# fp32 products over 192 features cut as 128 + 64 rows with paired halves, in a two-layer ViT tower

## The chip, the cores and the metric

The kernel runs on one core of a Trainium2 chip. The metric is the device time of one execution in microseconds (us). TensorE is called PE here and its weight loads PEld, VectorE is DVE, ScalarE is ACT, GpSimd is POOL and the SyncE DMA queue is SP.

## The reference, cut to what matters

Sixteen images become 36 patches each plus one class token, so 16 x 37 = 592 tokens of E = 192 features. Two layers follow, all in fp32 apart from one ternary part.

```python
h0 = tokens(x)                                   # layernorm, 768 -> 192, layernorm, cls, pos
x  = layernorm(h0)                               # layer 0, retention
q, k, v = silu(x @ Wq), silu(x @ Wk), silu(x @ Wv)
gate = sigmoid((x @ Wg1) @ Wg2)                  # 192 -> 16 -> 192, the low-rank gate
h1 = h0 + layernorm(((q k^T * decay) @ v * gate) @ Wo) ...
x  = rms_norm(...)                               # layer 0, grouped-query attention
q, k, v = rope(x @ w_qkv)                        # 12 query heads, 3 key and 3 value heads of 64
h  = softmax(q k^T, causal) @ v @ w_out + ...
p  = softmax(rms_norm(h) @ w_router)             # 16 experts, two per token
h2 = h1 + sum over the two experts of w * (silu(m @ gate_e) * (m @ up_e)) @ down_e
h2 = h2 + bitlinear attention(h2)                # layer 1, ternary weights, int8-like activations
x  = layernorm(h3)                               # layer 1, eight experts and a shared one, 192 -> 128 -> 192
s  = sigmoid(x @ gate_weight.T)                  # two of four groups, then two of eight experts
out = h3 + shared(x) + sum over experts of comb * (silu(x @ w1_e) * (x @ w3_e)) @ w2_e
```

A product over the 192 features is a contraction longer than the 128 rows of PE, so it is done as two accumulating matmuls.

## The kernel before, in words

Tokens are packed three images to a tile of 111 rows; six tiles make two groups of 333 columns (the second group has 259 live columns). Each engine has its own hand-written program, and semaphores order them. PSUM is a ring of four slots, each of two banks of 512 fp32 columns; `take` (line 311) waits until the slot's last user has released it. An fp32 matmul stands in the trace as two instructions (two passes), so a count of 24 is 12 matmuls. A transpose on PE is one instruction.

The places that the change touches follow in the order of time.

- **Columns.** `rows_to_columns` (line 351) turns a group's three tiles by six transposes, for each half of 96 features three, into one slot; then ACT's `columns` (1033, or 1056 and 1124 with a norm's weights) copies them to `x_t`, 96 partitions by two halves by 666 columns, and signals `x_t_ready` once.
- **Retention, lines 394 to 415.** For each group: three matmul units of q and k (402, each two banks by two halves of 96 rows), then v by `project_rows` (365), then the narrow gate (408: 192 to 16, padded to 96), a wait for ACT's copy of it (1045), and the wide gate (414: three matmuls over the padded 96 rows). ACT applies silu, copy and tanh in the same order. Then `energies` (423) begins, after v's silu.
- **Grouped-query attention, lines 477 to 488.** For each group four units of q and k (465), with the pair swap of the rope (474) behind them, then v (365). DVE's `h1_and_statistics` runs meanwhile.
- **First router, lines 573 to 577.** `project_rows` with 16 columns.
- **Sixteen experts in 19 blocks, `run_blocks` (626).** Not changed. It already cuts 192 as 128 + 64: line 645 does six matmuls over 128 rows, line 650 six over 64 rows in pairs, one on rows 0 to 63 and one on rows 64 to 127, which write different banks. The output product (661) and the transposes of the next block (634) use 128 rows.
- **Layer 1's experts, lines 782 to 807.** The shared expert's two sides are multiplied as soon as a group's columns are there (798); then the gate's logits (365, 8 columns); then for each expert `feed_up` (579) and, one expert behind, `feed_down` (589). `feed_up` takes a slot for the gate side, multiplies both groups and signals, then the same for the up side. ACT's `silu` (1161) and DVE's `hidden` (1598) release these two slots; `add_expert` (1607) releases those of `feed_down`. DVE chooses the experts between the logits and `hidden(1)` (lines 1750 to 1785).
- **Loads.** SP issues all weights (line 829 on) in one queue; the layer-1 weights `w13` (904) are loaded after the blocks.

## Time and profile before

| | us |
|---|---|
| median of 3 runs | 456.94 (456.88 to 457.56) |
| profiled execution | 457.24 |
| span from its first to its last instruction | 455.3 |
| PE busy | 355.1 (78%) |
| DVE busy | 238.6 (52%) |
| ACT busy | 117.9 (26%) |
| mean granted clock of PE | 0.846 of 2.4 GHz |

The span is what the views of the trace cover; 1.9 us of the profiled execution lie around it. Times within the trace count from the start of the span. A busy share is a mean over the whole span, so it does not tell which engine sets the pace of a stage.

### The profile page before, as it was taken

The page shows a single profiled execution, that of the slowest core. Times are in us where ns is not written, and L with a number is a line of the kernel's source. Part 1 is how long each engine was busy: PE and PEld are TensorE (multiplying, and loading weights), DVE is VectorE, ACT ScalarE, POOL GpSimd, SP SyncE. Part 2 cuts the span into 40 slices and gives each one's busy share as a digit, 9 for nine tenths or more (in the row PEclk, how much of TensorE's full clock was granted, in tenths as well). Part 3 has the DMA queues.
Part 4 walks back from the last instruction along what each step waited for, and adds up shares of the span by engine and source line. Part 5 has one row for each costly group of instructions (what it writes and reads, how often), then busy time and mean ns, then how long its engine had stood idle before and what let it go on. Part 6 is the DMA issues. An engine that isn't in the chain of part 4 may idle for free.

```text
span 455.3 us, 6744 instructions
## 1 busy us (share of the span) xinstructions
PE 355.1 (78%) x2515; PEld 280.6 (62%) x2515; DVE 238.6 (52%) x675; ACT 117.9 (26%) x340; POOL 87.4 (19%) x107
## 2 busy tenths in 40 slices
PE   5959975879979878841599999705798827999996
PEld 5936664746656546831499999604576614777774
DVE  1886067456365552457622222248688895264554
ACT  0143310112266661110232233102154401411000
POOL 0315002033410110030765542300000001000000
PEclk9969998679999997965599999955589965589999
DMA  8991000130000000550189993186000000000001
GB/s 273 316 244 42 0 3 1 39 116 2 1 0 2 1 1 1 183 190 0 49 246 345 305 302 120 38 190 135 0 1 2 1 0 1 1 0 1 0 2 40
DMA packets 24014, 36.40 MB, mean 80 GB/s; under 512 B 2940, under 2 KB 18764, under 8 KB 23980
## 3 DMA queue, kind: packets, MB, share of 16 engines
q1 hardware_dynamic: 22097, 31.55, 23.9%
q0 software_dynamic: 1824, 4.36, 3.0%
q8 instruction: 22, 0.36, 0.3%
q14 instruction: 13, 0.10, 0.1%
q10 hardware_dynamic: 58, 0.03, 0.0%
HBM read 32.92 MB, written 3.13 MB: 79 GB/s over the span
## 4 chain that ended last, share of the span: by engine, by line
PE 58%; DVE 21%; ACT 6%; DMA 5%; issue 5%; SPq 3%; POOL 1%; POOLq 0%; DVEq 0%
PE slot L585 8%; PE slot L645 6%; PE slot L661 5%; PE slot L465 5%; ACT area_e L1084 4%; PE slot L596 4%; DVE nmax L1407 4%; PE slot L650 4%; PE slot L402 4%; PE slot L365 4%; DMA wg_sb<-wg 3%; PE slot L548 3%; SPq L812 3%; PE slot L474 2%; PE slot L798 2%
## 5 line engine op out<-in xcount | busy, mean ns | idle before, releaser
L918 POOL TENSOR_TENSOR rstd<-var_eps,half_neg 111x3 f32<-111x3 f32 x20 | 17.3, 867 | 180.6 <-DVE var_eps L1258 89.5
L1581 DVE TENSOR_TENSOR area_c<-area_c,slot 128x384 f32<-128x384 f32 x19 | 10.5, 554 | 49.8 <-ACT area_c L1152 49.8
L585 PE MATMUL slot<-x_t,area_a 96*128 96x259 f32 (+1 forms) x128 | 36.5, 440 | 0.0
L585 PEld LDWEIGHTS slot<-x_t,area_a 96*128 96x128 f32 x128 | 25.1, 202 | 10.3 <-issue 3.2
L1084 ACT ACTIVATE area_e<-slot,nmax 111x111 f32<-111x111 f32 x72 | 24.3, 361 | 14.4 <-DVE nmax L1407 14.4
L997 POOL DMA_INDIRECT area_c<-xs_dram,area_d x19 | 21.3, 1123 | 24.9 <-issue 24.9
L1007 POOL DMA_INDIRECT ys_dram<-area_c,area_d x19 | 18.7, 985 | 31.5 <-DVE area_c L1588 31.2
L465 PE MATMUL slot<-x_t,wqk_sb 96*128 96x333 f32 x64 | 21.4, 487 | 4.1 <-DVE z L1267 3.1
L1603 DVE TENSOR_TENSOR area_c<-area_c,slot 128x333 f32<-128x333 f32 (+1 forms) x18 | 7.5, 460 | 30.8 <-PE slot L585 22.1
L692 PE MATMUL slot<-ident_bf,xn 111*96 111x111 bf16 x24 | 3.2, 305 | 25.1 <-DVE xn L1641 25.1
L1407 DVE TENSOR_REDUCE nmax<-slot 111x6 f32<-111x666 f32 x24 | 19.9, 833 | 5.0 <-PE slot L727 2.6
L596 PE MATMUL slot<-area_b,area_c 128*111 128x192 f32 (+1 forms) x108 | 20.1, 329 | 0.0
L465 PEld LDWEIGHTS slot<-x_t,wqk_sb 96*128 96x128 f32 x64 | 13.2, 209 | 11.2 <-DVE z L1267 3.6
L1140 ACT ACTIVATE area_c<-slot,norm_wide_sb 128x128 f32<-128x128 f32 x38 | 11.9, 364 | 30.9 <-PE slot L634 30.9
L1438 DVE TENSOR_TENSOR area_b<-slot,area_d 128x333 f32<-128x333 f32 x12 | 6.1, 505 | 25.7 <-ACT area_d L1095 15.9
L692 PEld LDWEIGHTS slot<-ident_bf,xn 111*96 111x96 bf16 x24 | 2.4, 193 | 26.1 <-DVE xn L1641 25.9
L402 PE MATMUL slot<-x_t,wqk_sb 96*128 96x333 f32 x48 | 17.1, 522 | 1.6 <-ACT x_t L1035 1.6
L645 PE MATMUL slot<-area_c,area_e 128*128 128x128 f32 x144 | 18.0, 275 | 0.0
L1334 DVE TENSOR_TENSOR area_e<-slot,decay 111x666 f32<-111x666 f32 x12 | 9.5, 843 | 16.2 <-PE slot L423 16.2
L596 PEld LDWEIGHTS slot<-area_b,area_c 128*111 128x111 f32 (+1 forms) x108 | 16.1, 165 | 3.1 <-issue 2.5
L1167 ACT ACTIVATE area_c<-slot 128x333 f32<-128x333 f32 (+1 forms) x18 | 6.5, 415 | 42.7 <-PE slot L585 41.8
L1152 ACT ACTIVATE area_c<-slot 128x384 f32<-128x384 f32 x19 | 9.3, 491 | 31.9 <-PE slot L650 31.9
(252 smaller groups left out, 796.6 us busy)
## 6 DMA issues: line engine op xcount, KB each, us to landing
area_e<-w_gate_up SPq DMA_DIRECT2D x12, 576.0 KB, 6.2
area_a<-w_gate_up SPq DMA_DIRECT2D x7, 576.0 KB, 5.6
area_e<-w_down SPq DMA_DIRECT2D x12, 288.0 KB, 4.9
area_a<-patches SPq DMA_DIRECT2D x6, 336.0 KB, 9.5
area_a<-w_down SPq DMA_DIRECT2D x7, 288.0 KB, 4.6
area_b<-patch_cols SPq DMA_DIRECT2D x2, 999.0 KB, 8.5
area_a<-w SPq DMA_DIRECT2D x2, 864.0 KB, 12.2
area_c<-ys_dram SPq DMA_DIRECT2D x4, 252.0 KB, 4.7
```

What stands on the lines that cost most here:

```text
L365: last = mm(by_tile(slot, w.shape[2])[:, i, :], lhs[:, c, tile_cols(t)], w[:, c, :], start=(c == 0), stop=(c == 1))
L402: last = mm(slot[:, b, 0:COLS], wqk1_sb[:, c, b, m, :], x_t[:, c, gcols(g)], start=(c == 0), stop=(c == 1))
L465: last = mm(slot[:, b, 0:COLS], wqk2_sb[:, c, 2 * u + b, :], x_t[:, c, gcols(g)], start=(c == 0), stop=(c == 1))
L585: last = mm(slot[:, g, 0:live_cols(g)], w(c, part), columns[:, c, gcols(g, live_cols(g))], start=(c == 0), stop=(c == 1))
L596: last = mm(by_tile(slot, rows=rows)[:, i, :], hid[:, n % 2, c, t * ROWS:t * ROWS + rows], down[:, c, :], start=(c == 0), stop=(c == piece ...
L645: mm(slot[:, side, m * BLOCK:(m + 1) * BLOCK], up_wide[n % HELD][:, at:at + 128], xb_t[:, n % 2, 0, :], start=(m == 0), stop=False, skip_g ...
L650: last = mm(slot[:, side, m * BLOCK:(m + 1) * BLOCK], up_tall[n % HELD][half, m * 128:(m + 1) * 128], xb_t[half, n % 2, 1, :], start=False ...
L661: last = mm(slot[:, 0, 0:E], hid_t[:, n % 2, c, :], down_w[n % HELD][:, c, :], start=(c == 0), stop=(c == 2))
L997: nc.gpsimd.indirect_dma_start(xb[:, n % XB, :], None, xs_dram, bass.IndirectOffsetOnAxis(ap=source_u[:, n:n + 1], axis=0)).then_inc(S[f"b ...
L1007: nc.gpsimd.indirect_dma_start(ys_dram, bass.IndirectOffsetOnAxis(ap=dest_u[:, n:n + 1], axis=0), yb[:, n % YB, :], None).then_inc(S[f"blo ...
L1084: last = fn(p_buf[:, (TILES + t) % PB, at, :], src[0:ROWS, b, i * ROWS:(i + 1) * ROWS], ACT.Exp, bias=nmax[:, t, at:at + 1], accum_out=rsu ...
L1407: return v.tensor_reduce(dst, src, AX.X, ALU.max, negate=True)
```

## The change

Each product over 192 features outside the ternary layer and the 16 experts is cut into 128 rows and 64 rows instead of 96 and 96. `x_t` becomes 128 partitions: its first plane holds features 0 to 127, its second plane features 128 to 191 twice, on partitions 0 to 63 and 64 to 127. Weights are laid out to match, and two products that share an input run their 64-row halves on the two halves of the partitions, one behind the other, into different banks. `columns` is now one copy of the 128 features, which signals, and two copies of the 64 features, which signal together. The products over tiles go to a new `project_split`: three matmuls over 128 rows, then a pair over 64 rows and a single one. The narrow gate moves ahead of q and k, its copy moves ahead of the silus on ACT, and the wide gate runs as three matmuls of 32 rows on three row groups. `feed_up` takes both slots at once and multiplies the 128-row part of both sides and groups before the 64-row part. Weight loads become fewer and contiguous.

```diff
             def rows_to_columns(src, g, key, ready, *freed_by):
                 slot = take(pe, key, *freed_by)
-                for c in range(2):
+                for c, rows in enumerate((128, KT)):
                     for i, t in enumerate(group_tiles(g)):
-                        last = tr(slot[0:KH, c, i * ROWS:(i + 1) * ROWS], src[:, t, c * KH:(c + 1) * KH],
+                        last = tr(slot[0:rows, c, i * ROWS:(i + 1) * ROWS], src[:, t, c * 128:c * 128 + rows],
                                   ident[0:ROWS, 0:ROWS])
-                last.then_inc(S[ready], 1)
+                    last.then_inc(S[ready], 1)
...
+            def project_split(lhs, w, g, key, ready, *freed_by):
+                slot = take(pe, key, *freed_by)
+                tiles = by_tile(slot, w.shape[2])
+                for i, t in enumerate(group_tiles(g)):
+                    mm(tiles[:, i, :], lhs[:, 0, tile_cols(t)], w[:, 0, :], start=(i % 2 == 0), stop=False,
+                       skip_group_check=True)
+                for i, side in ((0, half(0)), (2, half(1)), (1, half(0))):
+                    last = mm(tiles[:, i, :], lhs[side, 1, tile_cols(g * GROUP + i)], w[side, 1, :], start=False, stop=True,
+                              skip_group_check=True)
+                last.then_inc(S[ready], 1)
...
-                rows_to_columns(xn, g, ("x0_t", g), "x_turned", ("x_t_ready", g + 1))
-                pe.wait_ge(S["x_t_ready"], g + 1)
+                rows_to_columns(xn, g, ("x0_t", g), "x_turned", ("x_t_ready", 2 * g + 2))
+                slot = take(pe, ("g1", g), ("g1_copied", g + 1))
+                pe.wait_ge(S["x_t_ready"], 2 * g + 1)
+                mm(slot[0:KH, 0, 0:COLS], wg1_sb[:, 0, :], x_t[:, 0, gcols(g)], start=True, stop=False)
+                pe.wait_ge(S["x_t_ready"], 2 * g + 2)
+                mm(slot[0:KH, 0, 0:COLS], wg1_sb[half(0), 1, :], x_t[half(0), 1, gcols(g)], start=False,
+                   stop=True).then_inc(S["g1_done"], 1)
                 for m in range(3):
                     slot = take(pe, ("qk1", g, m), ("qk1_silu", 3 * g + m + 1))
                     for b in range(2):
-                        for c in range(2):
-                            last = mm(slot[:, b, 0:COLS], wqk1_sb[:, c, b, m, :], x_t[:, c, gcols(g)],
-                                      start=(c == 0), stop=(c == 1))
+                        mm(slot[:, b, 0:COLS], wqk1_wide[:, b, m, :], x_t[:, 0, gcols(g)], start=True, stop=False)
+                    for b in range(2):
+                        last = mm(slot[:, b, 0:COLS], wqk1_tall[half(b), m, :], x_t[half(b), 1, gcols(g)], start=False,
+                                  stop=True)
                     last.then_inc(S["qk1_done"], 1)
-                project_rows(x_t, wv1_sb, g, ("v1", g), "v1_done", ("v1_silu", g + 1))
-                slot = take(pe, ("g1", g), ("g1_copied", g + 1))
-                for c in range(2):
-                    last = mm(slot[0:KH, 0, 0:COLS], wg1_sb[:, c, :], x_t[:, c, gcols(g)], start=(c == 0), stop=(c == 1))
-                last.then_inc(S["g1_done"], 1)
+                project_split(x_t, wv1_sb, g, ("v1", g), "v1_done", ("v1_silu", g + 1))
                 pe.wait_ge(S["g1_copied"], g + 1)
-                for u, parts in enumerate(((0, 1), (2,))):
...
+                gates = [take(pe, ("gate1", g, u), ("gate1_tanh", 2 * g + u + 1)) for u in range(2)]
+                for m in range(3):
+                    r = 32 * m
+                    last = mm(gates[m // 2][:, m % 2, 0:COLS], wg2_sb[r:r + 32, :], g1_t[r:r + 32, gcols(g)], start=True,
+                              stop=True)
+                    if m:
+                        last.then_inc(S["gate1_done"], 1)
...
             def project_qk2(g, u):
...
+                    mm(slot[:, b, 0:COLS], wqk2_wide[:, 2 * u + b, :], x_t[:, 0, gcols(g)], start=True, stop=False)
+                if u == 0:
+                    pe.wait_ge(S["x_t_ready"], 4 + 2 * g + 2)
+                for b in range(2):
+                    last = mm(slot[:, b, 0:COLS], wqk2_tall[half(b), u, :], x_t[half(b), 1, gcols(g)], start=False, stop=True)
...
+            def up_wide_pass(slots, e, g):
+                for side in range(2):
+                    mm(slots[side][:, g, 0:live_cols(g)], w13_wide[:, e, side * FF1:(side + 1) * FF1],
+                       x_t[:, 0, gcols(g, live_cols(g))], start=True, stop=False)
+
+            def up_tall_pass(slots, e, g):
+                for side in range(2):
+                    last = mm(slots[side][:, g, 0:live_cols(g)], w13_tall[half(side), e, :],
+                              x_t[half(side), 1, gcols(g, live_cols(g))], start=False, stop=True)
+                    if g == GROUPS - 1:
+                        last.then_inc(S["ff_up"], 1)
+
+            def take_up(n):
+                return [take(pe, ("ff", n, side), ("ff_hidden" if side else "ff_silu", n + 1)) for side in range(2)]
+
+            def feed_up(n, e):
+                slots = take_up(n)
+                for g in range(GROUPS):
+                    up_wide_pass(slots, e, g)
+                for g in range(GROUPS):
+                    up_tall_pass(slots, e, g)
...
-            for c in range(2):
-                load(w13_sb[:, c], w13.rearrange("e (c p) n -> c p e n", p=KH)[c], "w_ff1_loaded")
+            load(w13_all[:], w13, "w_ff1_loaded")
...
+            def columns(key, n, g, dst, ready, norm=None):
+                slot = slot_of[key]
+                scale = (1.0, 1.0) if norm is None else (nwide_sb[:, norm, 0:1], nwide_sb[0:KT, norm, 1:2])
+                act.wait_ge(S["x_turned"], 2 * n - 1)
+                fn(dst[:, 0, gcols(g)], slot[:, 0, 0:COLS], ACT.Copy, scale=scale[0]).then_inc(S[ready], 1)
+                act.wait_ge(S["x_turned"], 2 * n)
+                for side in range(2):
+                    last = fn(dst[KT * side:KT * side + KT, 1, gcols(g)], slot[0:KT, 1, 0:COLS], ACT.Copy, scale=scale[1])
+                last.then_inc(S[ready], 1)
```

The shared expert, the two routers and both v products change in the same way, and the first router waits for both signals of its columns.

## Rows read from the trace of the kernel before

**Rows 1.** The page's slices: forty equal parts of the span, in tenths.

```profile
PEclk9969998679999997965599999955589965589999
GB/s 273 316 244 42 0 3 1 39 116 2 1 0 2 1 1 1 183 190 0 49 246 345 305 302 120 38 190 135 0 1 2 1 0 1 1 0 1 0 2 40
```

**Rows 2.** The page's chain that ended last, shares of the span by engine.

```profile
PE 58%; DVE 21%; ACT 6%; DMA 5%; issue 5%; SPq 3%; POOL 1%; POOLq 0%; DVEq 0%
```

**Rows 3.** Timeline of PE in one block: start, length, instructions merged by line.

```profile
241.75 1.50 PE L645 MATMUL slot<-area_c,area_e 128*128 128x128 f32 x12
243.19 0.94 PE L650 MATMUL slot<-area_c,area_e 64*128 64x128 f32 x12
244.06 1.24 PE L661 MATMUL slot<-area_e,area_c 128*128 128x192 f32 x6
```

**Rows 4.** Source view of line 645: ns of one instruction, minimum, median, maximum.

```profile
L645 PE MATMUL slot<-area_c,area_a x84: 273/275/422, 222.8 to 289.6; 128*128 128x128 f32 x84
```

**Rows 5.** Timeline of PE in the first block, at the lower clock.

```profile
222.80 2.77 PE L645 MATMUL slot<-area_c,area_a 128*128 128x128 f32 x12
225.49 1.65 PE L650 MATMUL slot<-area_c,area_a 64*128 64x128 f32 x12
```

**Rows 6.** Timeline of PE in the retention projections; idle before in brackets.

```profile
27.36 1.35 PE L356 MATMUL slot<-consts_sb,xn 111*96 111x111 f32 x6 [4.68 <-DMA wg_sb<-wg]
29.52 10.12 PE L402 MATMUL slot<-x_t,wqk_sb 96*128 96x333 f32 x24 [0.81 <-ACT x_t L1035]
41.42 1.28 PE L408 MATMUL slot<-x_t,wg_sb 96*96 96x333 f32 x4
43.24 1.95 PE L414 MATMUL slot<-area_d,wg_sb 96*128 96x333 f32 x6 [0.54 <-ACT area_d L1045]
45.03 0.74 PE L356 MATMUL slot<-consts_sb,xn 111*96 111x111 f32 x6
...
59.05 1.73 PE L423 MATMUL slot<-area_c 32*111 32x111 f32 x48
```

**Rows 7.** Timeline of ACT and DVE in the same stage.

```profile
28.75 0.72 ACT L1035 ACTIVATE x_t<-slot 96x666 f32<-96x666 f32 x1 [2.62 <-PE slot L356]
...
42.74 0.45 ACT L1045 ACTIVATE area_d<-slot 96x333 f32<-96x333 f32 x1 [0.47 <-PE slot L408]
44.67 1.07 ACT L1049 ACTIVATE area_a<-slot 128x666 f32<-128x666 f32 x2 [1.48 <-PE slot L414]
...
41.28 0.96 DVE L1267 TENSOR_SCALAR xn<-h,mean_var,rstd 111x192 f32<-111x192 f32 x3 [0.97 <-POOL rstd L918]
```

**Rows 8.** Timeline of PE in the grouped-query projections, third unit and second group.

```profile
97.19 4.72 PE L465 MATMUL slot<-x_t,wqk_sb 96*128 96x333 f32 x8 [3.05 <-DVE z L1267]
...
112.26 4.75 PE L465 MATMUL slot<-x_t,wqk_sb 96*128 96x333 f32 x16 [1.05 <-ACT x_t L1057]
```

**Rows 9.** Timeline of PE before and in layer 1's experts.

```profile
381.44 4.78 PE L798 MATMUL slot<-x_t,area_a 96*128 96x333 f32 x8 [0.90 <-ACT x_t L1035]
...
388.14 3.82 PE L798 MATMUL slot<-x_t,area_a 96*128 96x259 f32 x8 [0.81 <-ACT x_t L1035]
391.76 4.51 PE L365 MATMUL slot<-wr_sb,x_t 96*111 96x8 f32 x24
...
404.82 4.26 PE L585 MATMUL slot<-x_t,area_a 96*128 96x333 f32 x16
408.92 2.24 PE L596 MATMUL slot<-area_b,area_c 128*111 128x192 f32 x12
```

**Rows 10.** Timeline of ACT and DVE in the same stage.

```profile
407.12 0.73 ACT L1167 ACTIVATE area_c<-slot 128x333 f32<-128x333 f32 x2 [5.94 <-PE slot L585]
...
396.60 0.21 DVE L1753 TENSOR_TENSOR rt<-lg,gate_bias_sb 111x48 f32<-111x48 f32 x1 [3.69 <-ACT lg L1217]
...
403.84 0.84 DVE L1603 TENSOR_TENSOR area_c<-area_c,slot 128x333 f32<-128x333 f32 x2
...
409.19 0.83 DVE L1603 TENSOR_TENSOR area_c<-area_c,slot 128x333 f32<-128x333 f32 x2 [2.93 <-PE slot L585]
```

More of the change, by code:

```diff
@@ L574, in _ @@
                 pe.wait_ge(S["x_normed"], 4 + g + 1)
-                rows_to_columns(xr, g, ("m_t", g), "x_turned", ("m_t_ready", g + 1))
-                pe.wait_ge(S["m_t_ready"], g + 1)
-                project_rows(m_t, wr0_sb, g, ("logits0", g), "logits0_done", ("logits0_copied", g + 1))
-            def feed_up(n, w, columns):
-                for part in range(2):
-                    slot = take(pe, ("ff", n, part), ("ff_silu" if part == 0 else "ff_hidden", n + 1))
-                    for c in range(2):
-                        for g in range(GROUPS):
-                            last = mm(slot[:, g, 0:live_cols(g)], w(c, part), columns[:, c, gcols(g, live_cols(g))],
-                                      start=(c == 0), stop=(c == 1))
-                    last.then_inc(S["ff_up"], 1)
+                rows_to_columns(xr, g, ("m_t", g), "x_turned", ("m_t_ready", 2 * g + 2))
+                pe.wait_ge(S["m_t_ready"], 2 * g + 2)
+                project_split(m_t, wr0_sb, g, ("logits0", g), "logits0_done", ("logits0_copied", g + 1))
+            def up_wide_pass(slots, e, g):
[16 more added lines that the diff above has]
+                    up_tall_pass(slots, e, g)
             def feed_down(n, down, pieces, hidden_after):
@@ L791, in _ @@
                 pe.wait_ge(S["x_normed"], 6 + g + 1)
-                rows_to_columns(xn, g, ("x4_t", g), "x_turned", ("x_t_ready", 4 + g + 1))
+                rows_to_columns(xn, g, ("x4_t", g), "x_turned", ("x_t_ready", 8 + 2 * g + 2))
                 if not shared:
-                    shared = [take(pe, ("ff", 0, part), ("ff_silu" if part == 0 else "ff_hidden", 1)) for part in range(2)]
-                pe.wait_ge(S["x_t_ready"], 4 + g + 1)
-                for part in range(2):
-                    for c in range(2):
-                        last = mm(shared[part][:, g, 0:live_cols(g)], w13(0)(c, part), x_t[:, c, gcols(g, live_cols(g))],
-                                  start=(c == 0), stop=(c == 1))
-                    if g == GROUPS - 1:
-                        last.then_inc(S["ff_up"], 1)
+                    shared = take_up(0)
+                pe.wait_ge(S["x_t_ready"], 8 + 2 * g + 1)
+                up_wide_pass(shared, order[0], g)
+                pe.wait_ge(S["x_t_ready"], 8 + 2 * g + 2)
+                up_tall_pass(shared, order[0], g)
             for g in range(GROUPS):
-                project_rows(x_t, wr1_sb, g, ("logits1", g), "logits1_done", ("logits1_sigmoid", g + 1))
+                project_split(x_t, wr1_sb, g, ("logits1", g), "logits1_done", ("logits1_sigmoid", g + 1))
             for n in range(1, EXPERTS1 + 2):
                 if n <= EXPERTS1:
-                    feed_up(n, w13(n), x_t)
+                    feed_up(n, order[n])
                 feed_down(n - 1, w2_sb[:, order[n - 1]].unsqueeze(1), 1, n)
@@ L1050, in _ @@
                        scale=0.5).then_inc(S["gate1_tanh"], 1)
-            act.wait_ge(S["norm_cols_loaded"], 32)
+            act.wait_ge(S["norm_cols_loaded"], 16)
             for g in range(GROUPS):
-                act.wait_ge(S["x_turned"], 2 + g + 1)
-                for c in range(2):
-                    last = fn(x_t[:, c, gcols(g)], slot_of[("x1_t", g)][0:KH, c, 0:COLS], ACT.Copy,
-                              scale=ncol_sb[:, c, 0:1])
-                last.then_inc(S["x_t_ready"], 1)
+                columns(("x1_t", g), 2 + g + 1, g, x_t, "x_t_ready", norm=0)
                 for u in range(4):
@@ L1122, in _ @@
                 last.then_inc(S["rows_doubled"], 1)
-                act.wait_ge(S["x_turned"], 4 + g + 1)
-                for c in range(2):
-                    last = fn(m_t[:, c, gcols(g)], slot_of[("m_t", g)][0:KH, c, 0:COLS], ACT.Copy,
-                              scale=ncol_sb[:, c, 1:2])
-                last.then_inc(S["m_t_ready"], 1)
+                columns(("m_t", g), 4 + g + 1, g, m_t, "m_t_ready", norm=1)
             act.wait_ge(S["top0_ready"], 1)
@@ L1212, in _ @@
             for g in range(GROUPS):
[L1213 removed]
+                columns(("x4_t", g), 6 + g + 1, g, x_t, "x_t_ready")
             silu(0)
@@ L1877 @@
     qkv3 = a["L1_attn_w_qkv"].T
-    norm2, w_up = a["L0_ffn_norm2_w"], a["L0_ffn_w_gate_up"]
+    w_up = a["L0_ffn_w_gate_up"]
+    w1, w3 = (np.concatenate([a[f"L1_ffn_w{n}"], a[f"L1_ffn_sw{n}"][None]]).transpose(2, 0, 1) for n in (1, 3))
     arrays = {
```

101 lines of the change are left out of this document (46 added, 55 removed).

## The prediction

> **What bounds the kernel now.** I read the chain of waits first. PE holds 58% of it and DVE 21% [rows 2], so the kernel is a relay between the two, and a cut on PE pays only where PE ends last. I then followed the timeline through the stages that change. In the retention projections PE starts once and stops only briefly for ACT [rows 6]. In the grouped-query projections it stops once for DVE, 3.05 us, and once for ACT, 1.05 us [rows 8]. In layer 1's experts it never stops after 404.82 [rows 9]. All of these are PE's, apart from one DVE stretch that is dealt with below. The clock matters as much as the counts. The slices of PEclk stand near 5 where it was granted 1.2 GHz and near 9 at 2.4 GHz [rows 1]: low before 36 us, around 100 us, and from about 367 to 401 us. The projections run at both levels.
>
> **Prices.** Four numbers do the work.
>
> One pass of 128 columns: twelve passes of line 645 last 1.50 us, the last one 0.275, so eleven steps take 1.225, or 0.111 each [rows 3, 4]. At the low clock it is (2.77 - 0.42) / 11 = 0.214 [rows 4, 5].
>
> One pass of 333 columns: line 414 takes six passes from 43.24 to 45.03 after a wait. With 0.105 for the first weight load (below), that is 0.28 a pass [rows 6]. An expert's `feed_up`, 404.82 to 408.92, is eight passes of 333 and eight of 259 columns plus 0.105, so one of 259 takes 0.22 [rows 9]. At the low clock I double both: 0.56 and 0.44. By the steps of line 661, 192 columns cost 0.162.
>
> A pair: line 650 makes twelve 64-row passes from 243.19 to 244.06, 0.87 us [rows 3]. If both halves run at once they need six steps, 0.67. So I take the overlap as complete, with 0.20 left over.
>
> A change between 128 and 64 rows: from 241.75 to 243.19 line 645 takes 1.44 where twelve steps are 1.34, so about 0.09 passes before the first 64-row pass. The same is lost on the way back. After each change one more weight load lies bare: line 661's six passes last 1.24, of which five steps of 0.162 and one length of about 0.33 explain 1.14, so 0.10. A change costs 0.09 + 0.105 = 0.20 us, in and out 0.39. At the low clock the lines start 2.69 apart against 2.57 for twelve steps, and line 650 takes 1.65 against 0.42 + 5 x 0.214, so 0.12 + 0.16, about 0.30 a change [rows 5]. The bounds for 333 columns, which no row shows, are 0 and 0.40 a change.
>
> The Trainium skill's page TensorEngine Tiling (Array Packing), section Overview, gives up to twice the speed for a contraction of 64 or less, and says beside it that a switch of tiling mode drains the engine. By the first alone, line 650 would take 0.67, and the second speaks against this change. The trace has 0.87, so it sides with the drain.
>
> So a pair of products of 333 columns was 8 x 0.28 = 2.24 and becomes 4 x 0.28 + 2 x 0.28 + 0.39 = 2.07: only 0.17 saved of a possible 0.56. At the low clock it is 4.48 against 3.96. `project_split` over 192 columns goes from 12 to 10 steps, 1.95 to 2.01, a small loss.
>
> **Retention projections: -4.2.** The columns come sooner. The old code waited for six transposes and a 666-column copy of 0.72. The new code waits for three transposes and a 333-column copy, 0.45 by the nearest row [rows 7]. At the low clock this saves 0.56 + 0.27 = 0.83, so the narrow gate starts at 28.7 instead of 29.52. Its first half takes 1.3; the two small copies finish under it. With two changes it ends at 31.7. Behind this wait stand all of q, k and v. ACT's silus queue behind the copy of the narrow gate, but have nothing to do before. The old q and k passes last 10.12 where 24 at full clock need 6.8, so about eleven ran low, to 35.8 [rows 6]; I leave the clock there. Then the first unit ends at 35.7, the other two at 39.8, v at 41.8. The wide gate on three row groups takes one third of its old 1.7 and its changes: 42.7, where the old code stood at 45.03. The wait for ACT's copy between the gates, 0.54, is gone because the copy now runs under q and k. This is just behind DVE, whose second group is ready at 41.28 + 0.96 = 42.24 [rows 7]; a bigger gain would be lost there. In the second group ACT's tanh after the wide gate, 1.07, holds the first copy back to 43.7, so PE starts at 44.2. The narrow gate ends at 45.8, q and k at 52.0, v at 54.0, its silu at about 54.85, where the old `energies` began at 59.05. The overlap of three row groups is not in the rows; without it the first group loses 1.1.
>
> **Grouped-query projections: -2.3.** Before the DVE wait two units save 0.34, and DVE starts that much sooner because its rotation waits for these units. The third runs low, -0.5, the fourth -0.17. In the second group the columns come 0.7 sooner by the same halving, and four units save 0.68. The two v cost 0.12.
>
> **First router: 0.** Ten steps and two changes instead of twelve steps cost 0.2; the earlier first copy gives about 0.15 back. The bound is +0.4.
>
> **Before the experts: -1.9 on PE.** At the low clock the shared expert starts 0.83 sooner, at 380.6. Four wide passes and the first load take 2.4, two paired steps 1.12, two changes 0.6: 384.7 instead of 386.0. The second group ends at 389.4 instead of 391.76 [rows 9]. The logits become dearer: 4.51 / 24 is 0.187 a pass, and ten steps with two changes are 2.47 against 2.25, twice. They end 1.9 earlier, at 394.3.
>
> **Experts: -2.0 and -4.2.** DVE's choice of experts starts with the logits, at 396.60, and `hidden(1)` ends at 403.84 + 0.84 = 404.68 [rows 10]. The new `feed_up(2)` takes both slots at once, so it waits for that, at 404.68 - 1.9 = 402.8 instead of 404.82: -2.0. What PE saves in `feed_up(1)` is lost under this DVE stretch. Then seven experts remain. Each was 4.10 and becomes 0.105 + 4 x 0.28 + 4 x 0.22 + 2 x 0.28 + 2 x 0.22 + 0.39 = 3.50, so 7 x 0.60 = 4.2. `feed_down` is untouched.
>
> **Loads: 0.** The first attention's weights shrink by 24 KB of 1.2 MB, by the shapes. PE's start at 27.36 also waits for DVE's first group. The layer-1 load is one instead of two; its traffic ends in the 28th slice [rows 1], some 60 us before its use.
>
> **Sum.** -4.2 - 2.3 - 2.0 - 4.2 = -12.7, so the profiled execution of 457.24 becomes 444.5. The median lies 0.3 below it, so I predict 444.2.
>
> **Rivals.**
>
> *The clock rises sooner.* With shorter stops PE is nearly unbroken from 380.6 to 389.4, where the old code stopped twice and got 2.4 GHz back only about 401 [rows 1, 9]. If it now comes near 387, the logits and DVE's start move by about 3.2 more: 441. Against it: the unit at 97.19 ran low for all its 4.72 us without a stop [rows 8].
>
> *The clock is granted later or longer low.* All stages shift against it; one or two more low stretches in PE's stages cost 2 to 7 us: 449.
>
> *The slots of `feed_up` come late.* Both sides now end together, so silu and `hidden` lie entirely under `feed_down`. ACT's 0.73, DVE's 0.83 [rows 10], 0.16 of PE's tail and 0.2 of signals make 1.9; `feed_down` lasts 2.2 [rows 9]. That fits by 0.3. If it were 1 us longer, seven rounds give 451. The Trainium skill's TensorEngine Tiling (Array Packing), section Performance Considerations, warns that tiling does not speed up the emptying of PSUM. By that rule this is the rival; the sum by rows still has it fit.
>
> *Slower: the pairs do not overlap at 333 columns.* The rows show pairs of 128 columns only. Serial pairs would give back 0.56 for each of 14 units, 1.0 for each of 8 experts, 1.1 for each of 2 wide gates and about 4 in the low-clock parts, some 22 us: 466. It decides once less than 43% of the overlap is left (12.7 of 22 given back). Against it: the six steps of line 650 follow each other at the same 0.11 as passes over all rows, and the pair of 333 columns differs in length alone.
>
> *The changes cost nothing.* 72 changes at 0.2 to 0.3 are 16 us more, less about 2.5 lost behind DVE: 431. Rows 3 speak against it.
>
> *Nothing comes of it*, because DVE's chains end last everywhere: 457. Rows 6 and 9 speak against it.
>
> **How the numbers follow.** The forecast has 0.55, with 441.5 to 447 as its own range; the sooner clock 0.17; the longer low clock 0.10; late slots 0.07; no overlap 0.06; free changes 0.03; nothing 0.02. The range of 438 to 452 takes in the first four and most of the bounds, and leaves out some 0.15. A difference of 0.2%, 0.9 us, is about what a measurement of this kernel can tell from no change. Faster by more: 0.91; within: 0.03; slower: 0.06.
>
> **What would show it.** Right: 64-row passes of 333 columns in pairs 0.28 apart; about 0.4 lost around each pair; `energies` near 54.9; the second group's transposes near 42.7; expert rounds of about 5.65 us instead of 6.27, with no stop of PE before `feed_up` from the third on, and one short stop for DVE before the second. Wrong: pair passes 0.56 apart, PE waiting for `hidden` in each round, PEclk below 9 after 400 us, or DVE's second group ending after PE's first.

## The result, and the profile after

The changed kernel takes 447.93 us (median of 4 executions, 441.92 to 450.24), the kernel before on the same chip 456.91 (456.22 to 457.56). The ratio is 0.9714, interval 0.9639 to 0.9789. Executions of both kernels differ in where TensorE's clock is low, and the ratios with an interval leave the longest ones out, while medians take all; so 447.93 / 456.91 is 0.980. The profiled execution took 445.72, with a span of 443.7 and a mean granted clock of 0.85. So the gain is 9.0 us by the medians and 11.5 by the profiled pair; the forecast was 12.7.

The page of the changed kernel, clock by slices, and its chain by engines, to be held against [rows 1, 2]:

```profile
PEclk9979997889999988955899999955555995789999
...
PE 56%; DVE 25%; ACT 7%; issue 5%; DMA 3%; POOL 2%; SPq 0%; POOLq 0%; DVEq 0%
```

PE's share of the chain falls, DVE's rises by four points. The low slices near the 28th are more than before, those behind the 33rd fewer.

Timeline of PE in the retention projections of the changed kernel, against [rows 6]:

```profile
27.49 1.34 PE L358 MATMUL slot<-consts_sb,xn 111*128 111x111 f32 x6 [3.92 <-DVE xn L1292]
28.90 1.40 PE L416 MATMUL slot<-x_t,wg_sb 128*96 128x333 f32 x2
...
41.08 0.84 PE L433 MATMUL slot<-area_d,wg_sb 32*128 32x333 f32 x6
42.52 0.79 PE L358 MATMUL slot<-consts_sb,xn 111*128 111x111 f32 x6 [0.61 <-DVE xn L1292]
...
45.09 1.39 PE L423 MATMUL slot<-x_t,wqk_sb 128*128 128x333 f32 x4
46.41 0.83 PE L425 MATMUL slot<-x_t,wqk_sb 64*128 64x333 f32 x4
47.17 1.39 PE L423 MATMUL slot<-x_t,wqk_sb 128*128 128x333 f32 x4
...
53.31 0.83 PE L433 MATMUL slot<-area_d,wg_sb 32*128 32x333 f32 x6
54.12 2.07 PE L444 MATMUL slot<-area_c 32*111 32x111 f32 x48
```

A unit lasts from 45.09 to 47.17, 2.08 us, where 2.07 was forecast. Its four 64-row passes take 0.76: two steps of 0.28 and one change of 0.20. The wide gate's six passes have 0.81 us in the second group (53.31 to 54.12), which is two steps of 0.28, one change and 0.05: the three row groups overlap completely. Before the second group's transposes PE stands 0.61 us for DVE.

Timeline of PE before and in layer 1's experts, against [rows 9]:

```profile
377.85 2.56 PE L604 MATMUL slot<-x_t,area_a 128*128 128x333 f32 x4
380.34 1.48 PE L609 MATMUL slot<-x_t,area_a 64*128 64x333 f32 x4
...
387.14 2.26 PE L604 MATMUL slot<-x_t,area_a 128*128 128x333 f32 x8
...
395.78 3.92 PE L604 MATMUL slot<-x_t,area_a 128*128 128x333 f32 x8 [2.93 <-DVE area_c L1628]
399.63 1.27 PE L609 MATMUL slot<-x_t,area_a 64*128 64x333 f32 x8
400.83 2.33 PE L632 MATMUL slot<-area_b,area_c 128*111 128x192 f32 x12
403.09 2.26 PE L604 MATMUL slot<-x_t,area_a 128*128 128x333 f32 x8
405.28 1.27 PE L609 MATMUL slot<-x_t,area_a 64*128 64x333 f32 x8
406.48 2.33 PE L632 MATMUL slot<-area_b,area_c 128*111 128x192 f32 x12
408.73 2.26 PE L604 MATMUL slot<-x_t,area_a 128*128 128x333 f32 x8
```

Rounds are 5.65 us (403.09 to 408.73) and PE never stops in them. Before the second routed `feed_up` it stops 2.93 us for `hidden(1)`, as forecast. Not forecast is what follows: that `feed_up`'s wide passes take 3.92 instead of 2.26, at 1.2 GHz (the trace has the clock low from 396.1 to 399.5).

The whole span by stages, each from PE's first instruction of one stage to that of the next. x1 is the input of the grouped-query attention, x4 that of layer 1's experts. The columns "before again" and "after again" are executions of the same two kernels that were profiled again among the experiments (e12, e1).

| stage, us | before | before again | after | after again |
|---|---|---|---|---|
| first transposes to `energies` | 31.7 | 30.8 | 26.6 | 27.0 |
| to the x1 transposes | 23.7 | 23.7 | 23.7 | 23.7 |
| grouped-query projections | 45.1 | 44.4 | 41.3 | 41.7 |
| attention, to the router's transposes | 64.3 | 64.2 | 63.6 | 65.3 |
| router and 19 blocks | 118.4 | 118.8 | 116.8 | 118.4 |
| ternary stage | 68.7 | 77.1 | 76.9 | 77.1 |
| x4 transposes to the second routed `feed_up` | 25.6 | 20.1 | 19.4 | 19.4 |
| from there to the end | 50.5 | 50.5 | 47.9 | 47.8 |
| span | 455.3 | 457.0 | 443.7 | 447.9 |

Against the first column the change seems to lose 8.2 us in the ternary stage, whose code is untouched, and to win 6.2 us behind it. Against "before again" the loss vanishes and 0.7 of the win is left. The experiments tell why.

### The profile page after: what moved, and what is told of

The parts are those of the page before. It is cut to its first block, busy times and chain, and to the rows that moved or that the text cites. A ratio compares the mean times of both kernels' runs of the same rounds, so it can differ in the third digit from the quotient of the medians.

```text
span 443.7 us, 6762 instructions
## 1 busy us (share of the span) xinstructions
PE 346.9 (78%) x2515; PEld 261.7 (59%) x2515; DVE 239.2 (54%) x675; ACT 122.4 (28%) x352; POOL 88.0 (20%) x107
## 4 chain that ended last, share of the span: by engine, by line
PE 56%; DVE 25%; ACT 7%; issue 5%; DMA 3%; POOL 2%; SPq 0%; POOLq 0%; DVEq 0%
PE slot L681 6%; PE slot L697 5%; ACT area_e L1113 5%; PE slot L604 4%; PE slot L686 4%; PE slot L571 3%; PE slot L632 3%; PE slot L763 3%; DVE nmax L1432 3%; DVE stats L1269 3%; PE slot L485 2%; PE slot L497 2%; PE slot L609 2%; PE slot L546 2%; PE slot L466 2%
## 5 line engine op out<-in xcount | busy, mean ns | idle before, releaser
L604 PE MATMUL slot<-x_t,area_a 128*128 128x333 f32 (+1 forms) x72 | 23.5, 472 | 3.3 <-DVE area_c L1628 2.9
L1165 ACT ACTIVATE area_c<-slot,norm_wide_sb 128x128 f32<-128x128 f32 x38 | 11.9, 364 | 30.8 <-PE slot L670 30.8
L604 PEld LDWEIGHTS slot<-x_t,area_a 128*128 128x128 f32 x72 | 14.2, 209 | 10.4 <-issue 6.2
L1177 ACT ACTIVATE area_c<-slot 128x384 f32<-128x384 f32 x19 | 9.3, 491 | 30.8 <-PE slot L686 30.8
L681 PEld LDWEIGHTS slot<-area_c,area_e 128*128 128x128 f32 x144 | 17.0, 192 | 0.0
L1638 DVE SCALAR_TENSOR_TENSOR h<-slot,rt,h 111x192 f32<-111x192 f32 (+1 forms) x48 | 16.2, 407 | 0.0
L1113 ACT ACTIVATION_READ_ACCUMULATOR area_e<-slot,nmax 111x1 f32 x72 | 15.6, 216 | 0.0
L994 POOL TENSOR_TENSOR area_d<-area_d,consts_sb 128x333 f32<-128x333 f32 x16 | 13.7, 883 | 9.0 <-ACT area_d L1096 9.0
```

What stands on the lines that cost most here:

```text
L604: mm(slots[side][:, g, 0:live_cols(g)], w13_wide[:, e, side * FF1:(side + 1) * FF1], x_t[:, 0, gcols(g, live_cols(g))], start=True, stop=F ...
L681: mm(slot[:, side, m * BLOCK:(m + 1) * BLOCK], up_wide[n % HELD][:, at:at + 128], xb_t[:, n % 2, 0, :], start=(m == 0), stop=False, skip_g ...
L994: last = nc.gpsimd.tensor_tensor(rcos[:, n % 2, b, :].rearrange("p (i s) -> p i s", s=SEQ), raw[:, n % 2, b, :].rearrange("p (i s) -> p i ...
L1113: last = fn(p_buf[:, (TILES + t) % PB, at, :], src[0:ROWS, b, i * ROWS:(i + 1) * ROWS], ACT.Exp, bias=nmax[:, t, at:at + 1], accum_out=rsu ...
L1638: last = v.scalar_tensor_tensor(dst[0:rows, t, :], by_tile(slot_of[("down", n, g)], rows=rows)[:, i, :], weight(t, rows), dst[0:rows, t, : ...
```

## The experiments

Theory: PE's terms are as forecast, and what is missing is the clock in the ternary stage and DVE's choice of experts. Rivals: the pairs overlap only in part; the changes cost more; the new order loses what the split wins. Each time stands beside the kernel before on the same chip.

| | median us (executions) | before | ratio, interval |
|---|---|---|---|
| e1 the changed kernel again | 449.53 (7) | 459.60 | 0.9601, 0.9529 to 0.9674 |
| e2 `hidden(1)` sooner | 446.83 (6) | 459.60 | 0.9572, 0.9488 to 0.9656 |
| e3 dense ternary products | 443.70 (6) | 459.60 | 0.9657, 0.9611 to 0.9704 |
| e4 twice the changes | 448.81 (1) | 459.60 | |
| e5 halves in turn | 457.32 (1) | 460.47 | |
| e6 narrow gate last | 447.29 (1) | 460.47 | |
| e7 choice spread | 446.00 (6) | 460.47 | |
| e8 spread and dense | 439.11 (6) | 460.47 | 0.9577, 0.9526 to 0.9628 |
| e9 before, dense | 453.99 (6) | 459.42 | 0.9862, 0.9825 to 0.9899 |
| e10 grouped units | 438.73 (6) | 459.42 | 0.9541, 0.9510 to 0.9572 |
| e11 dense in both groups | 437.23 (6) | 459.42 | 0.9479, 0.9429 to 0.9528 |
| e12 before again | 459.41 (12) | 459.16 | 1.0007, 0.9977 to 1.0037 |

No ratio was formed for e4 to e7; they are read by their profiles.

**e1: the changed kernel, unchanged.**

> The changed kernel once more, nothing edited. Four executions lay between 441.9 and 450.2, those of the kernel before between 456.2 and 457.6. Theory: the work is the same each time, and what differs is how long the ternary stage stays at 1.2 GHz; in the profile shown it stayed there until 344.9 and three of its tiles took 8.0 us instead of 5.9. Then times come again between 441 and 451, and a low mean clock goes with a long span. Rival: the four were chance of that chip and the times now lie within 2 us of each other.

Its executions spread from 440.9 to 450.67, as expected: four between 449.53 and 450.67 with a mean clock of 0.825 to 0.836, three between 440.9 and 445.07 with 0.842 to 0.856. The profiled one took 449.96. Its changed stages are within 0.4 us of the first profile; attention and blocks are 1.8 and 1.6 longer, where the clock was low longer. The ternary stage, in which the theory sought the difference, has the same length in both (76.9 and 77.1), so that part of the theory failed for this pair; no execution near 441 was profiled.

**e2: the first routed `hidden` ahead of the rest of the choice.**

```diff
             two_largest(rt[1][:], 4, rt[2][:, :, 0:4])
+            hidden(1, 1, 0)
...
```

> DVE does hidden(1) in the middle of the choice of experts, after the choice of groups, instead of behind all of it; the same work. Theory: the stop of 2.9 us on PE before feed_up(2), and the low stretch of 3.4 us behind it, come from taking both slots at once while hidden(1) stands behind the choice. Then the stop goes to under 0.5 us, no low stretch follows, and from the logits to the end it is 3 to 5 us shorter than the changed kernel, median 2 to 5 us less. Rival: the next wait on DVE (add_expert behind a later choice, holding the slots of feed_down) takes its place and less than 1 us is won.

```profile
397.71 2.26 PE L604 MATMUL slot<-x_t,area_a 128*128 128x333 f32 x8
399.90 1.27 PE L609 MATMUL slot<-x_t,area_a 64*128 64x333 f32 x8
402.39 2.33 PE L632 MATMUL slot<-area_b,area_c 128*111 128x192 f32 x12 [1.22 <-DVE h L1638]
```

PE no longer stops before the second routed `feed_up`, its passes run at 2.4 GHz, and from the x4 transposes to the end it takes 63.9 instead of 67.3; the median is 2.7 below e1's on the same chip. But adding the shared expert now stands behind the whole choice, and the second `feed_down` waits 1.22 us for its slot: a stall moved, and shrank.

**e3: the ternary q and k products of the second group made twice** (the second making writes the same values over the first).

```diff
-                    for b in range(2):
+                    for b in list(range(2)) * (1 + g):
                         for c in range(2):
                             at = b * 384 + m * 128
```

> The q and k products of the second group in the ternary stage are computed twice into the same place, so twelve passes of 333 columns more; nothing else differs. Theory: the changed kernel lost some 8 us in this unchanged stage because the clock rose only at 344.9, three tiles later than in the kernel before; a longer run of wide passes lets it rise at its end every time. Then the low stretch ends before 332 (counted from the span's start, some 11 us after the second group's first product), the stage from the first masked scores of tile 1 to the last layernorm's transposes takes 47 to 49 us instead of 55, and the median is 441 to 446 in spite of 3 to 6 us of added passes. Rival: the clock is not what holds the stage; then the added passes show in full and the median is 451 to 454.

Work was added and the stage shrank: 300.49 to 370.17, 69.7 us instead of 76.9. What differs is the clock: six matmuls (twelve instructions) of the masked scores' line 763 take 1.46 in the changed kernel until 340 us, here 0.84 from 323 us on. Stretches of the two kernels, columns: stretch, length, busy us (and instructions) of PE, PEld, DVE, ACT and POOL, granted clock, DMA share, GB/s. The changed kernel:

```profile
299.50:321.50 22.00, 17.91 (x89) 12.31 (x90) 15.97 (x50) 5.45 (x13) 0.94 (x1) 0.50 0.00 0
321.50:376.40 54.90, 41.60 (x400) 32.41 (x398) 41.64 (x99) 17.81 (x29) 2.59 (x3) 0.69 0.00 1
```

With the products doubled:

```profile
300.50:323.40 22.90, 19.11 (x100) 13.15 (x101) 15.78 (x50) 4.96 (x12) 0.94 (x1) 0.54 0.00 0
323.40:370.20 46.80, 31.48 (x402) 24.41 (x400) 41.27 (x100) 18.07 (x30) 2.60 (x3) 0.88 0.01 2
```

After the products the same some 400 instructions of PE take 46.8 at 0.88 and 54.9 at 0.69, with DVE equally busy (41.3 and 41.6). The stage is no chance of this execution: seven profiles of the changed kernel without the doubling (the first, e1, e2, e4 to e7) have 76.5 to 77.2 us there, the four with it (e3, e8, e10, e11) 67.8 to 70.4. In time the doubling takes away long executions and does not shorten short ones: e3's six lie between 439.27 and 444.82, where e1 has three between 440.9 and 445.07 and four above 449.5.

**e4: each group's wide and 64-row passes together in `feed_up`,** four changes an expert instead of two.

```diff
                 for g in range(GROUPS):
                     up_wide_pass(slots, e, g)
-                for g in range(GROUPS):
                     up_tall_pass(slots, e, g)
```

> feed_up goes from 128 to 64 rows and back for each group of columns instead of once, so two more changes in each of eight experts; the same passes. Theory: each change costs 0.20 us at full clock, so a round grows from 5.65 to 6.04 us. Rival 1: changes cost nothing by themselves and the 0.4 us around a pair is something else: round 5.65. Rival 2: a bare weight load alone costs (0.105): round 5.86.

```profile
403.80 1.39 PE L604 MATMUL slot<-x_t,area_a 128*128 128x333 f32 x4
405.11 0.83 PE L609 MATMUL slot<-x_t,area_a 64*128 64x333 f32 x4
405.87 1.14 PE L604 MATMUL slot<-x_t,area_a 128*128 128x259 f32 x4
...
409.84 1.39 PE L604 MATMUL slot<-x_t,area_a 128*128 128x333 f32 x4
```

Rounds of 6.04 instead of 5.65: two changes more cost 0.39, 0.195 each. The price of 0.20, read from passes of 128 columns, holds at 333.

**e5: both sides' 64-row parts on rows 0 to 63,** so that they can't overlap.

```diff
...
-                    last = mm(slots[side][:, g, 0:live_cols(g)], w13_tall[half(side), e, :],
-                              x_t[half(side), 1, gcols(g, live_cols(g))], start=False, stop=True)
+                    last = mm(slots[side][:, g, 0:live_cols(g)], w13_tall[half(0), e, side * FF1:(side + 1) * FF1],
+                              x_t[half(0), 1, gcols(g, live_cols(g))], start=False, stop=True)
...
```

> In layer 1's experts both sides' 64-row parts read rows 0 to 63 (their weights stand there too), so that the two passes of a pair share their rows and follow each other; the counts of passes, the changes and the result stay. If the pairs really ran at once at 333 and 259 columns, each of the seven later experts gets 2 x 0.28 + 2 x 0.22 = 1.0 us longer: rounds of 6.65 instead of 5.65, which is longer than the 6.27 of the kernel before, and some 8 us on the whole. If the gain of the experts came from something else than the overlap (fewer waits, a cheaper weight load), the rounds stay near 5.65. If half of the overlap was had, they come near 6.15.

```profile
393.57 3.92 PE L604 MATMUL slot<-x_t,area_a 128*128 128x333 f32 x8
...
408.82 2.26 PE L604 MATMUL slot<-x_t,area_a 128*128 128x333 f32 x8
411.01 2.27 PE L609 MATMUL slot<-x_t,area_a 64*128 64x333 f32 x8
413.20 2.33 PE L632 MATMUL slot<-area_b,area_c 128*111 128x192 f32 x12
415.46 0.83 PE L604 MATMUL slot<-x_t,area_a 128*128 128x333 f32 x2
```

Rounds are 6.64 us; the 64-row passes take 2.27 instead of 1.27. The overlap is complete at these widths, and without it the experts are slower than before the change (6.27). The rival of pairs that do not overlap falls. The first row, before any round, shows wide passes of 3.92 at the low clock without a stop of PE ahead of them.

**e6: the narrow gate behind v again,** its copy behind v's silu.

```diff
+                slot = take(pe, ("g1", g), ("g1_copied", g + 1))
+                mm(slot[0:KH, 0, 0:COLS], wg1_sb[:, 0, :], x_t[:, 0, gcols(g)], start=True, stop=False)
...
                 pe.wait_ge(S["g1_copied"], g + 1)
...
```

> In the retention projections the narrow gate's two products go back behind v, and its copy behind v's silu; all the splitting stays. Theory: the order is a small part of the 4.9 us that the stage gained. In the first group the wait for the copy of the narrow gate (0.54 in the kernel before) comes back, but 0.61 of it was idle time for DVE anyway; in the second it shows. So the energies start 0.3 to 1.2 us later after the first transposes than the 26.6 of the changed kernel. Rival: the order carries the stage, because q and k no longer have the copies' time covered: 3 us or more. Rival: nothing, below 0.2.

```profile
42.24 1.17 PE L358 MATMUL slot<-consts_sb,xn 111*128 111x111 f32 x6 [0.81 <-DVE xn L1293]
43.39 2.59 PE L418 MATMUL slot<-x_t,wqk_sb 128*128 128x333 f32 x4
...
46.67 1.39 PE L418 MATMUL slot<-x_t,wqk_sb 128*128 128x333 f32 x4
...
54.88 0.83 PE L434 MATMUL slot<-area_d,wg_sb 32*128 32x333 f32 x6 [0.54 <-ACT area_d L1079]
```

The stage takes 28.4 us instead of 26.6, 1.7 more, above the expected 0.3 to 1.2. Of it 1.2 is clock: the first wide passes of the second group ran low, 2.59 instead of 1.39. The rest, 0.5, is the wait of 0.54 for the copy; the first group's, equally long, was lost under DVE as expected. In this one execution the order is worth about half a microsecond, and most of the stage's gain stands without it. Whether the low stretch comes with the order is not shown.

**e7: the choice of experts spread.**

```diff
             two_largest(rt[1][:], 4, rt[2][:, :, 0:4])
+            hidden(1, 1, 0)
...
+            add_expert(0, h[3], lambda t, rows: 1.0)
             two_largest(rt[1][:], 8, rt[2][:, :, 0:8])
+            hidden(2, 0, 0)
...
```

> DVE's work at the start of the experts in another order: hidden of the first routed expert after the first search for the two largest, then the adding of the shared expert, then the second search, then hidden of the second routed expert, then the rest. Theory: both stops of PE go, the 2.93 before the second routed feed_up and the 1.22 that the earlier experiment got before the second feed_down; PE runs without a stop from the first feed_down on. From the x4 transposes to the end 67.3 in the changed kernel, 63.9 with the one move, now about 62.7. In time: 4.6 us less than the changed kernel in the same state of the ternary stage. Rival: the choice ends later and the weights of the experts come too late for adding the first routed expert, so that a stop of about 1 us stands before the third feed_down: 63.7.

```profile
390.42 2.33 PE L632 MATMUL slot<-area_b,area_c 128*111 128x192 f32 x12
392.68 2.26 PE L604 MATMUL slot<-x_t,area_a 128*128 128x333 f32 x8
394.87 1.27 PE L609 MATMUL slot<-x_t,area_a 64*128 64x333 f32 x8
396.07 2.33 PE L632 MATMUL slot<-area_b,area_c 128*111 128x192 f32 x12
398.32 2.26 PE L604 MATMUL slot<-x_t,area_a 128*128 128x333 f32 x8
```

Both stops are gone, and all rounds are 5.65. This execution's clock runs as in the first profile of the changed kernel (x4 transposes at 376.35 and 376.43), so the pair can be compared: span 438.9 instead of 443.7, 4.8 us less. The stop itself was 2.93; 1.66 was the low clock behind it.

**e8: e7 and e3 together.**

> The order of the experiment before this one, and the ternary q and k products of the second group made twice, as in the third experiment. Theory: the two gains lie in different stages and add up: about 4.6 from the order and about 7 from the clock of the ternary stage against executions with the long low stretch, so about 439 profiled or timed, below 0.97 times the changed kernel's 449 and about 0.955 of the kernel before. Rival: PE's time won before the experts moves the low stretch into the experts, and the sum is 3 us or more short of that.

439.11, all six executions between 437.1 and 439.82: the sum came out. The spread is 2.7 us where e1's was 9.8, and all six lie below the shortest of e1's, 440.9. The ternary stage takes 70.3.

**e9: the kernel before, with e3's edit.**

> The kernel before, with one edit: the ternary q and k products of the second group made twice, as in the third experiment. It tells whether that gain is one that the changed kernel needs more. Theory: in the profiled execution of the kernel before, PE got 2.4 GHz back 22 us after the ternary stage's first transposes, about when the doubling gave it back in the changed kernel (21 us); only its slower executions have the long low stretch. So the stage comes out near 69 to 70 us instead of 68.7, and the median gains what the longer executions lose: 0 to 5 us, ratio 0.99 to 1.0. Rival: the clock has nothing to do with the changed kernel's loss there, and both kernels gain the same 6 us, ratio 0.987 or below, with a stage of 62 us or less.

My theory failed and the rival's ratio came, 0.9862, but not its stage of 62 us or less. The stage took 72.6, more than the 68.7 on which the theory was built, and still the median fell by 5.4. That holds together only if 68.7 is not the stage's usual length; e12 was run for that.

**e10: on e8, all wide passes of q and k before all pairs.**

```diff
+                units = [take(pe, ("qk1", g, m), ("qk1_silu", 3 * g + m + 1)) for m in range(3)]
                 for m in range(3):
-                    slot = take(pe, ("qk1", g, m), ("qk1_silu", 3 * g + m + 1))
                     for b in range(2):
-                        mm(slot[:, b, 0:COLS], wqk1_wide[:, b, m, :], x_t[:, 0, gcols(g)], start=True, stop=False)
+                        mm(units[m][:, b, 0:COLS], wqk1_wide[:, b, m, :], x_t[:, 0, gcols(g)], start=True, stop=False)
+                for m in range(3):
...
```

> The eighth kernel (order of the choice, doubled products), and in the retention projections all six wide passes of q and k first, then the three pairs of 64-row passes: two changes instead of six in each group. Theory: four changes at 0.20 are 0.8 us in the second group, while the first group's gain is lost waiting for DVE; from the second group's transposes to the energies 10.8 instead of 11.6, and 438.3 instead of 439.1. Rival: the silus start later and hold the slots back, so that PE stops before the wide gate: 11.6 or more. Rival: it is the pairs, not the changes, that cost the 0.4, and nothing moves.

```profile
34.18 5.96 PE L423 MATMUL slot<-x_t,wqk_sb 128*128 128x333 f32 x12 [2.48 <-DVE y L1325]
...
47.80 3.63 PE L423 MATMUL slot<-x_t,wqk_sb 128*128 128x333 f32 x12
51.36 1.95 PE L426 MATMUL slot<-x_t,wqk_sb 64*128 64x333 f32 x12
53.24 1.23 PE L379 MATMUL slot<-wv_sb,x_t 128*111 128x192 f32 x6
```

In the second group q and k take 5.44 us (47.80 to 53.24) instead of 6.23: four changes fewer are 0.79, again 0.20 each. From the second group's transposes to the energies it is 11.3 us and not the 10.8 expected: PE waits 0.87 for ACT's copy of the columns, where e8 has 0.35. And three slots taken at once reach into one that DVE still reads in the first group, a new stop of 2.48; from the first transposes the energies start after 28.5 us, in e8 after 26.6. In time nothing is gained (438.73 and 439.11, ratios 0.9541 and 0.9577 with intervals that overlap).

**e11: on e8, the first group's ternary products doubled too** (`list(range(2)) * 2`).

> The eighth kernel with the first group's ternary q and k products doubled too. Theory: the clock decides the stage, and more work of PE ahead of its masked scores brings 2.4 GHz back at the same place or sooner; the doubled products of the first group cost about 4 us at the low clock where PE sets the end. If the clock comes back one tile of 8.0 us sooner, the stage gains 2 and loses 4: about 441. If it comes back at the same place: 443. Rival: the first group's products are hidden behind DVE and cost nothing, 437 to 439.

437.23, as the rival had it: the first group's doubled products hide behind DVE, whose masked scores start 9.6 us after the stage's first transposes, as before. The stage takes 67.8; the executions spread from 433.78 to 442.83. Against the kernel before it is 0.9479: of all the versions run it has the lowest median, though e10's, 1.5 us above, lies within its spread.

**e12: the kernel before, unchanged.**

> The kernel before, unchanged, profiled once more. It tells whether its ternary stage, 68.7 us from the stage's first transposes to the x4 transposes in the one execution profiled so far, is its usual one. Theory: the length of the low-clock stretch there varies from execution to execution in both kernels, and the profiled execution of the kernel before was one of its quick ones (456.9 where its medians on two other chips were 459.4 to 460.5). Then an execution of about 460 shows a stage of 71 to 77, and the 8.2 us that the changed kernel lost there are not all its own. Rival: the changed kernel brings PE into the stage in such a way that the clock stays low longer, and the kernel before keeps 68 to 70 whatever its time.

Its ternary stage takes 77.1 us. The first profile of the kernel before:

```profile
310.50:332.50 22.00, 17.91 (x89) 12.32 (x90) 15.96 (x50) 5.45 (x13) 0.95 (x1) 0.50 0.18 39
332.50:379.20 46.70, 31.55 (x399) 24.36 (x399) 40.90 (x99) 17.58 (x29) 2.60 (x3) 0.87 0.00 1
379.20:404.80 25.60, 23.87 (x80) 18.05 (x80) 11.47 (x75) 7.13 (x11) 0.85 (x1) 0.57 0.00 1
```

The same kernel again:

```profile
309.30:331.30 22.00, 17.89 (x89) 12.28 (x90) 16.00 (x50) 5.42 (x13) 0.94 (x1) 0.50 0.16 37
331.30:386.40 55.10, 41.77 (x401) 32.54 (x399) 41.67 (x99) 17.84 (x29) 2.60 (x3) 0.69 0.00 1
386.40:406.50 20.10, 18.38 (x81) 13.75 (x81) 10.74 (x73) 7.13 (x11) 0.85 (x1) 0.76 0.01 1
```

Its first routed `feed_up`, against 4.26 in its later rounds:

```profile
398.54 5.93 PE L585 MATMUL slot<-x_t,area_a 96*128 96x333 f32 x16
```

Stretch by stretch it is the changed kernel's pattern (22.00 at 0.50, then 54.9 at 0.69). Up to the end of the 22.00 the two executions agree; then one is granted 2.4 GHz at once and the other some 23 us later. So the 8.2 us need no change to be lost: the kernel before loses them too. How often each kernel does is not shown: of the kernel before there are two profiles, 68.7 and 77.1, and all seven of the changed kernel without the doubling have 76.5 or more, so the rival that the change makes the long stretch more frequent is not excluded. What lay low in one execution's ternary stage lay low before the experts in the other (0.57 and 0.76).

## Why the prediction was right, and where not

The forecast was 444.2 in a range of 438 to 452 and faster; the median is 447.93. The direction and the range held, the middle was 3.7 too low. That the profiled pair's 11.5 comes so near the 12.7 is in part luck: against the first profile, on which the sum stood, the four forecast stages win 17.6 (5.1, 3.7, 6.2 and 2.6), and the rest loses 6.0, the ternary stage alone 8.2.

**Prices: right.** Measured are 2.08 a unit (2.07), 5.65 a round, 0.195 and 0.20 a change (e4, e10), overlap complete (e5). The Trainium skill's TensorEngine Tiling (Array Packing), section Tiling Modes, says under Key Properties that a switch of tiling mode drains the engine; the trace agrees with a cost at each switch: e4 measures 0.39 for two, drain and bare weight load together. The runs do not measure the two parts apart. Changes that cost nothing (431) and pairs that do not overlap (466) are out.

**Retention -4.2: right.** It was -4.1 against "before again" and -5.1 against the first profile, whose clock was low there until 35.9 instead of 34.1. The cap by DVE was met at 42.52 (42.7 forecast), `energies` at 54.12 (54.9). The forecast left the clock low to 35.8; the changed kernel had it back at 34.3, so that ACT's tanh, which was to hold the second group back until 43.7, ended at 43.02:

```profile
41.95 1.07 ACT L1082 ACTIVATE area_a<-slot 128x666 f32<-128x666 f32 x2
```

"Before again" had the clock back at 34.1, so the -4.1 compares like with like.

**Grouped-query -2.3: right in kind.** It was -3.1 against "before again". The additional 0.8 is clock on balance, mainly the swap behind the third unit, 1.49 instead of 2.22, since the clock came back at 95.7 and in "before again" at 102.4.

**First router 0: right.** From its second transposes to the blocks both kernels take 22.31.

**Experts -2.0 and -4.2: the step that failed.** The stop for `hidden(1)` came as described, 2.93 us, but I costed only the wait. The low clock behind it made that round 7.31 instead of 5.65, so the seven rounds gave -2.6 and not -4.2. What was mis-sized is the term -4.2, by 1.66. Five profiles have a stop of 2.5 to 3.0 us there (the first, e1, e3, e4, e6), and in each a low stretch follows; in the five without it (e2, e7, e8, e10, e11) none does. But e5 and "before again" have the same 3.4 us at or just behind the logits' end, without such a stop (3.92 for wide passes in e5, 5.93 instead of 4.26 in e12), so the stop is one occasion and not the only one. The -2.0 was -0.7 against "before again": I had taken the low clock to 401 us as the kernel's own.

**The base: the other failed step.** The sum stood on one execution's clock. In the four changed stages the sums against "before again" are -10.6 for the first profile and -9.9 for e1; the other stages, whose terms were forecast as nothing, add -2.8 and +0.8. I put these down to the clock: the low stretch before and in the blocks lasts 27.3 us in the first profile (187.9 to 215.2), 30.8 in e1 and 30.7 in "before again". The medians' gains, 9.0 and 10.1, lie there. My rival of a longer low clock (449, 0.10) gave a number near the median for a wrong reason: it spoke of the change shifting PE's stages against the clock, but the kernel before has the same long stretch (e12).

**Late slots (451): did not occur.** PE never stops between rounds, although silu and `hidden` now lie entirely under `feed_down`. **The sooner clock (441)** was seen in part: PE got 2.4 GHz back at 382.4; but "before again" had it back at 392.5 too, so most of the difference to 401 need not be the change's.

What stays open: what decides in an execution when the clock comes back in the ternary stage. With the doubled products that stage took 67.8 to 70.4 in the changed kernel, where it took 76.5 to 77.2 without them; in the kernel before 72.6, which lies between its two profiles without them. Whether the added work or the mere delay of what follows brings the clock back sooner was not separated.

## What to carry to other kernels

Cutting a contraction of 192 as 128 + 64 with paired halves pays only as far as pairs are batched: here a pair of products saves two passes of 0.28 and pays two changes of 0.20, so put as many passes as the slots allow between two changes, and see first who still holds the slots. When PE gets faster, look for the next engine's serial chain at the seam of the stages; a stop there can cost more than its length, if the clock is low behind it. Before a sum is set against one profiled execution, profile the kernel a second time: here two executions of one kernel differed by 8.4 us in one stage.

## What the runs showed of the hardware that was not expected

PE worked 17.9 of 22.0 us in the ternary stage at a granted clock of 0.50, and in one kernel's two executions the same instructions then went on at 0.87 or at 0.69, over 46.7 or 55.1 us. In the first profile of the changed kernel PE's records show no gap from 321.46 to 344.84, and the clock was at 1.2 GHz all that time. Adding matmuls there lowered the median: by 5.8 us from e1 to e3, where the long executions went and the short ones stayed as they were, and by 5.4 us in the kernel before (e9), where five of six executions, 451.64 to 454.59, lie below all eleven of the unchanged kernel beside them (456.08 and up) and the sixth took 467.5.

A stop of 2.93 us was followed by 3.4 us at 1.2 GHz, which cost 1.66 us; without the stop (e7) both were gone, 4.8 us on the whole. The same 3.4 us at 1.2 GHz came in e5 and e12 without such a stop.
